# Selective scan over segments without padded columns: delta*u and the carried state made by other engines

### What does this kernel compute?

```python
def step(h, inp):
    u_t, d_t, b_t, c_t = inp
    dA = jnp.exp(d_t[..., None] * A)
    dBu = (d_t * u_t)[..., None] * b_t[:, None, :]
    h = dA * h + dBu
    y = jnp.einsum('bdn,bn->bd', h, c_t)
    return (h, y)
...
y = ys.transpose(1, 0, 2)
return y + u * D_skip
```

### What does the change do?

The segments lose their extra column: 2,048 columns are scanned, and a segment's first input becomes decay * kept state + delta*u*B at its first position, with the decay of that position left at 0 in the scan's own row. ScalarE makes the 16 first decays of a channel tile (new `first_decays`), GpSimd multiplies them with the kept state and puts the products behind delta*u, and ScalarE copies both, 272 columns, into PSUM (`move_du`, which was VectorE's). VectorE's small operation for the first column becomes a scalar_tensor_tensor that reads all its operands but B from PSUM.

```diff
-    SEG = TC + 1
...
-        du = [arena.take(TC) for _ in range(2)]
-        dA = [arena.take(HN * SEG) for _ in range(2)]
-        hb = [arena.take(HN * SEG) for _ in range(4)]
+        du = [arena.take(TC + NS) for _ in range(2)]
+        dA = [arena.take(HN * TC) for _ in range(2)]
+        hb = [arena.take(HN * TC) for _ in range(4)]
+        first_dA = [arena.take(NS) for _ in range(2)]
...
-        dbu = banks[:, 0:HN * SEG].rearrange("p (n t) -> p n t", n=HN)
-        one = banks[:, HN * SEG:HN * SEG + 1]
-        du_ps = banks[:, 5 * 512 - TC:5 * 512]
+        dbu = banks[:, 0:HN * TC].rearrange("p (n t) -> p n t", n=HN)
+        du_ps, carried_ps = bank[4][:, 0:TC], bank[4][:, TC:TC + NS]
+        du_carried_ps = bank[4][:, 0:TC + NS]
...
-                pool.tensor_tensor(du[c % 2], delta[b][:, c, :], u_t[r], ALU.mult).then_inc(sem("B_du"), 1)
+                pool.tensor_tensor(du[c % 2][:, 0:TC], delta[b][:, c, :], u_t[r], ALU.mult).then_inc(sem("B_du"), 1)
+                pool.wait_ge(sem("B_first_decays"), n + 1)
+                at_least(pool, sem("B_state_kept"), 2 * (n + 1 - NB * CI))
+                pool.tensor_tensor(du[c % 2][:, TC:TC + NS], first_dA[c % 2], state[:, b, c, :], ALU.mult)\
+                    .then_inc(sem("B_first_made"), 1)
...
+            def first_decays(q, b, c):
+
+                n = NB * CI * q + CI * b + c
+                if c in (0, HC):
+                    act.wait_ge(sem("B_delta_made"), 2 * (2 * q + b) + 1 + c // HC)
+                at_least(act, sem("B_first_made"), n - 1)
+                act.activation(first_dA[c % 2], A_neg[:, c * NS:(c + 1) * NS], ACT.Exp, scale=delta[b][:, c, 0:1])\
+                    .then_inc(sem("B_first_decays"), 1)
+
+            def move_du(q, b, c):
+
+                n = NB * CI * q + CI * b + c
+                act.wait_ge(sem("B_first_made"), n + 1)
+                act.wait_ge(sem("B_du"), n + 1)
+                at_least(act, sem("B_started"), 2 * n)
+                act.activation(du_carried_ps, du[c % 2], ACT.Copy).then_inc(sem("B_du_moved"), 1)
...
                         decays(q, b, c, h)
+                        if h == 0:
+                            move_du(q, b, c)
+                        elif c < CI - 1:
+                            first_decays(q, b, c + 1)
+                        elif not last:
+                            first_decays(*after(q, b), 0)
...
-            def move_du(q, b, c):
-
-                n = NB * CI * q + CI * b + c
-                dve.wait_ge(sem("B_du"), n + 1)
-                at_least(dve, sem("B_started"), 2 * n)
-                dve.tensor_tensor(du_ps, one.broadcast_to([P, TC]), du[c % 2], ALU.mult)\
-                    .then_inc(sem("B_du_moved"), 1)
...
                 at_least(dve, sem("B_scanned"), m)
-                at_least(dve, sem("B_state_kept"), m + 1 - 2 * NB * CI)
-                dve.tensor_tensor(dbu[:, :, 0], one.broadcast_to([P, HN]), state[:, b, c, h * HN:(h + 1) * HN],
-                                  ALU.mult).then_inc(sem("B_carried"), 1)
                 if h == 0:
                     dve.wait_ge(sem("B_du_moved"), n + 1)
-                dve.tensor_tensor(dbu[:, :, 1:SEG],
-                                  du_ps.rearrange("p (o t) -> p o t", o=1).broadcast_to([P, HN, TC]),
-                                  Brep[b][:, h * HN:(h + 1) * HN, :], ALU.mult).then_inc(sem("B_started"), 1)
+                states = slice(h * HN, (h + 1) * HN)
+                dve.scalar_tensor_tensor(out=dbu[:, :, 0], in0=Brep[b][:, states, 0], scalar=du_ps[:, 0:1],
+                                         in1=carried_ps[:, states], op0=ALU.mult, op1=ALU.add)\
+                    .then_inc(sem("B_carried"), 1)
+                dve.tensor_tensor(dbu[:, :, 1:TC],
+                                  du_ps[:, 1:TC].rearrange("p (o t) -> p o t", o=1).broadcast_to([P, HN, TC - 1]),
+                                  Brep[b][:, states, 1:TC], ALU.mult).then_inc(sem("B_started"), 1)
...
-                dve.tensor_tensor_scan(hb[(2 * c + h) % 4], dA[h], banks[:, 0:HN * SEG], 0.0, ALU.mult, ALU.add)\
+                dve.tensor_tensor_scan(hb[(2 * c + h) % 4], dA[h], banks[:, 0:HN * TC], 0.0, ALU.mult, ALU.add)\
                     .then_inc(sem("B_scanned"), 1)
```

More of the change, by code:

```diff
@@ L231, in metaformer_layer @@
         LOG_STEPS = len(LOG_SQUARES) + 2
-        B_CONSTANTS = 6 + 2 * len(LOG_SQUARES) + 1 + len(LN_CONSTANTS)
+        B_CONSTANTS = 5 + 2 * len(LOG_SQUARES) + 1 + len(LN_CONSTANTS)
         DVE_STATS = (10, 12)
@@ L592, in times_c @@
                 pool.wait_ge(sem("B_state_kept"), m + 1)
-                hv = seg(hb[(2 * c + h) % 4])[:, :, 1:SEG]
+                hv = seg(hb[(2 * c + h) % 4])
                 pool.tensor_tensor(hv, hv, Crep[b][:, h * HN:(h + 1) * HN, :], ALU.mult)\
@@ L901, in keep_state @@
                 act.wait_ge(sem("B_scanned"), m + 1)
-                act.activation(state[:, b, c, h * HN:(h + 1) * HN], seg(hb[(2 * c + h) % 4])[:, :, TC], ACT.Copy)\
+                act.activation(state[:, b, c, h * HN:(h + 1) * HN], seg(hb[(2 * c + h) % 4])[:, :, TC - 1], ACT.Copy)\
                     .then_inc(sem("B_state_kept"), 1)
@@ L909, in decays @@
                 for n in range(HN):
-                    ins = act.activation(seg(dA[h])[:, n, 1:SEG], delta[b][:, c, :], ACT.Exp,
+                    ins = act.activation(seg(dA[h])[:, n, 1:TC], delta[b][:, c, 1:TC], ACT.Exp,
                                          scale=A_neg[:, c * NS + h * HN + n:c * NS + h * HN + n + 1])
                 ins.then_inc(sem("B_decays"), 1)
+            def first_decays(q, b, c):
[11 more added lines that the diff above has]
+                act.activation(du_carried_ps, du[c % 2], ACT.Copy).then_inc(sem("B_du_moved"), 1)
             def skip(q, b, c):
@@ L1028, in _ @@
                         square(0, 0, i, k)
+                    first_decays(0, 0, 0)
             for b in range(NB):
@@ L1202, in sums @@
                         ins = pe.matmul(yT_ps[:, a * P:(a + 1) * P],
-                                        seg(hb[(2 * c + h) % 4])[:, k, 1 + a * P:1 + (a + 1) * P], ident,
+                                        seg(hb[(2 * c + h) % 4])[:, k, a * P:(a + 1) * P], ident,
                                         start=False, stop=(h == 1 and k == HN - 1 and a == TT - 1),
@@ L1500, in _ @@
             dve.memset(log_c, -LOG_LEAD * LOG_ROOT).then_inc(sem("B_set_up"), 1)
-            dve.memset(one, 1.0).then_inc(sem("B_set_up"), 1)
             for t, value in zip(ln_c, LN_CONSTANTS):
@@ L1566, in group_b @@
                         elif c < CI - 1:
-                            move_du(q, b, c + 1)
                             inputs(q, b, c + 1, 0)
                         elif not last:
-                            move_du(*after(q, b), 0)
                             inputs(*after(q, b), 0, 0)
@@ L1575, in group_b @@
                                 aggregate(*before(q, b))
-            move_du(0, 0, 0)
             inputs(0, 0, 0, 0, True)
```

### What did one profiled run look like?

The page is one execution under the profiler, slowest core; times in us unless marked ns, Lnnn a source line. Parts: engine busy times, 40 slices in busy tenths (PEclk is TensorE's granted clock), DMA queues, the critical chain, the costliest instruction groups (busy, mean ns, idle before and its releaser), DMA issues.

```text
span 6802.6 us, 83032 instructions
## 1 busy us (share of the span) xinstructions
PE 5305.6 (78%) x27178; PEld 4300.8 (63%) x27178; DVE 4929.3 (72%) x3802; ACT 3782.3 (56%) x8026; POOL 3644.7 (54%) x1871
## 2 busy tenths in 40 slices
PE   6999985767676766676666666666289999999999
PEld 5666654555555555555555555554188888888888
DVE  5666659999999999999999999997833223322332
ACT  3333337777777777777777777775023323323332
POOL 1111108888888888888888888886201111111111
PEclk9999986777777777777777777777599999999999
DMA  2222233222222223222222222221102212221220
GB/s 89 95 89 95 89 90 82 69 68 68 70 70 67 70 65 72 67 73 61 75 63 75 65 75 65 73 66 36 51 19 75 66 26 75 74 64 32 74 71 7
DMA packets 385307, 454.72 MB, mean 67 GB/s; under 512 B 30387, under 2 KB 312115, under 8 KB 384530
## 3 DMA queue, kind: packets, MB, share of 16 engines
q1 hardware_dynamic: 364946, 414.84, 21.5%
q0 software_dynamic: 20096, 36.68, 2.9%
HBM read 332.12 MB, written 122.88 MB: 67 GB/s over the span
## 4 chain that ended last, share of the span: by engine, by line
PE 28%; POOL 24%; issue 23%; DVE 9%; POOLq 1%; ACT 0%; DVEq 0%; DMA 0%; SPq 0%; ACTq 0%
POOL buffer L594 11%; POOL buffer L609 5%; PE banks L1384 4%; PE banks L1366 4%; PE banks L1386 4%; PE banks L1385 4%; PE banks L1368 4%; PE banks L1367 4%; DVE buffer L1541 3%; DVE banks L1530 3%; POOL buffer L626 2%; POOL buffer L602 2%; POOL buffer L584 2%; POOL buffer L614 2%; PE banks L1349 0%
## 5 line engine op out<-in xcount | busy, mean ns | idle before, releaser
L594 POOL TENSOR_TENSOR buffer<-buffer 128x2048 f32<-128x2048 f32 x512 | 2135.7, 4172 | 428.3 <-ACT buffer L902 426.9
L1541 DVE TENSOR_TENSOR_SCAN buffer<-buffer,banks 128x2056 f32<-128x2056 f32 x512 | 2271.2, 4436 | 53.5 <-DVE banks L1530 11.5
L1202 PE MATMUL banks<-buffer 128*128 128x128 f32 x8192 | 1536.3, 366 | 626.4 <-POOL buffer L594 625.2
L1202 PEld LDWEIGHTS banks<-buffer 128*128 128x128 f32 x8192 | 1397.2, 195 | 784.9 <-POOL buffer L594 769.3
L910 ACT ACTIVATE buffer<-buffer 128x256 f32<-128x256 f32 x4096 | 1683.6, 494 | 0.0
L1530 DVE TENSOR_TENSOR banks<-banks,buffer 128x2048 f32<-128x2048 f32 x512 | 1175.0, 2295 | 0.0
L759 POOL DMA_INDIRECT out_dram<-buffer x80 | 130.4, 1630 | 1580.1 <-DVE buffer L1818 1209.1
L1078 ACT ACTIVATE buffer<-banks,buffer 128x256 f32<-128x256 f32 (+1 forms) x640 | 296.7, 466 | 1195.4 <-PE banks L1368 1195.4
L1366 PE MATMUL banks<-buffer 128*128 128x256 f32 (+1 forms) x2560 | 713.7, 279 | 1.5 <-DVE buffer L1777 1.5
L1368 PE MATMUL banks<-buffer 128*128 128x256 f32 (+1 forms) x2560 | 713.2, 279 | 0.0
L1367 PE MATMUL banks<-buffer 128*128 128x256 f32 (+1 forms) x2560 | 712.6, 278 | 0.0
(11 more groups left out here) (206 smaller groups left out, 9155.0 us busy)
## 6 DMA issues: line engine op xcount, KB each, us to landing
buffer<-xdbl_d SPq DMA_DIRECT2D x256, 384.0 KB, 7.1
buffer<-in_w SPq DMA_DIRECT2D x64, 1024.0 KB, 7.8
z_d<-buffer SPq DMA_DIRECT2D x32, 1024.0 KB, 6.0
u_d<-buffer SPq DMA_DIRECT2D x32, 1024.0 KB, 6.6
buffer<-u_d SPq DMA_DIRECT2D x256, 128.0 KB, 2.2
buffer<-xdbl_d SPq DMA_DIRECT2D x128, 256.0 KB, 4.9
buffer<-z_d SPq DMA_DIRECT2D x256, 128.0 KB, 2.1
buffer<-in_x SPq DMA_DIRECT2D x32, 512.0 KB, 4.7
```

What stands on the lines that cost most here:

```text
L594: pool.tensor_tensor(hv, hv, Crep[b][:, h * HN:(h + 1) * HN, :], ALU.mult)\
L1202: ins = pe.matmul(yT_ps[:, a * P:(a + 1) * P], seg(hb[(2 * c + h) % 4])[:, k, 1 + a * P:1 + (a + 1) * P], ident, start=False, stop=(h == 1 ...
L1541: dve.tensor_tensor_scan(hb[(2 * c + h) % 4], dA[h], banks[:, 0:HN * SEG], 0.0, ALU.mult, ALU.add)\
```

### What were the times without the change?

| | |
|---|---|
| median of 3 runs | 6806.9 us (6801.87 to 6815.67) |
| profiled execution, its own time | 6804.34 us |
| its span in the trace | 6802.6 us |
| mean granted TensorE clock, share of full speed | 0.841 |
| VectorE busy over the span | 4929.3 us (72%) |
| ScalarE busy over the span | 3782.3 us (56%) |
| GpSimd busy over the span | 3644.7 us (54%) |
| scan L1541, 512 instructions | 2271.2 us, 4436 ns each |
| inputs L1530, 512 instructions | 1175.0 us, 2295 ns each |
| delta*u to PSUM L1513, 256 instructions | 104.3 us, 407 ns each |
| kept states to first columns L1526, 512 instructions | 86.9 us, 170 ns each |

### Did it help?

Faster: a run takes 0.55% less time than it did.

The changed kernel took 6770.7 us (median of 5, 6769.8 to 6773.7) against 6806.9 us before: ratio 0.9945, 95% interval 0.9931 to 0.9960, 36 us less. The forecast was 6763 us in a range of 6742 to 6792.

What follows compares the result with a forecast made beforehand. VectorE was taken to set stage B's pace, busy 782.59 of 800 us. Gains of 41 us (copy) and 13 us (columns) less 10 us (scalar's read) made 44 us off 6806.9 us: 6763 us, range 6742 to 6792.

Steps and rivals of the forecast that it cites:

- the third term: First-column operation on VectorE becomes a scalar_tensor_tensor: 0.02 us each charged for the scalar's read, 10 us lost.
- The copy of delta*u taken from VectorE: Stage B, VectorE's queue: dropping the copy gives 0.16 us per period, 41 us, though it looks like 104 us.
- Eight columns fewer: VectorE's scan and inputs in stage B: about 17 ns and 9 ns less, 0.05 us per period, 13 us.
- Slack for the work moved: ScalarE's copy in stage B: 3 us of slack before it is needed, some left at the group's edge.

### Why was the prediction nearly right?

The main cause of the 36 us is that VectorE, which sets the pace of the scan's stage (busy 782.59 of 800 us before, 780.51 after), has less to do and to wait for between one scan's end and the next one's start: 14.04 us per period (7.07 + 6.97) instead of 14.20 (7.18 + 7.02), and 44.9 us less from the stage's first scan to its last. The greatest part of it is the copy of delta*u that left VectorE's queue, some 37 us. The forecast (6763 us against 6770.7 measured) got the total nearly right, and two of its three terms; the third was too small, and two effects that it left out went in opposite directions. That the total came so near is in part luck: 23 us of the third term and 7 us at the stage's start were missing on one side, 17 us of a wait on the other.

In what follows the first-column operation is VectorE's small operation of 8 columns that makes the segments' first inputs, and the large operation is the one behind it that makes the rest.

- **The copy of delta*u taken from VectorE, put at 41 us and not at its busy time of 104 us: right in size.** The copy lay partly in time in which VectorE had to wait for the scan anyway. In the loop the half period with the copy lost 0.11 us: 0.03 by the shorter scan and inputs, against a first-column operation that delays them 0.07 us more, which leaves about 0.15 us, 37 us over 256 periods, for the copy's place. Giving the copy back to VectorE alone made the changed kernel 84 us slower (6855.2 us), more than that, because the new first-column operation reads the copied values and had to wait until the copy had ended: 0.53 us behind its start, where the operation before stood 0.32 us behind it. With the copy on VectorE and the first-column operation reading SBUF in its place, the half period took 7.17 us where GpSimd didn't disturb it, instead of 7.38. A price of a copy read from the kernel before holds only as long as the same instruction is its first reader.
- **Eight columns fewer, put at 13 us: right.** The scan went from 4436 to 4420 ns, the inputs from 2295 to 2281 ns: 30 ns x 512 = 15 us.
- **The scalar_tensor_tensor in place of a tensor_tensor, put at 0.02 us each, 10 us: wrong, the term was mis-sized.** The estimate took one of 80 columns with an immediate scalar, a plain number in the instruction (241 ns), for the pattern; this one reads its scalar from memory, takes 239 ns for 8 columns, and the inputs start 0.15 us behind it instead of 0.08. With a tensor_tensor in its place (the product with delta*u left out) the kernel took 6739.6 us, and the stage 32.9 us less: the term is 33 us. A better pattern stood in the same trace of the kernel before: with 512 columns a scalar_tensor_tensor took 692 ns with an immediate scalar, as a tensor_tensor did, and 752 ns (median of 384) with a scalar from memory. 60 ns x 512 would have been 31 us.
- **A wait that went away, not in the sum.** The old first-column operation waited for the scan and for the kept state, and only the second wait stood on it. The wait for the scan stood on a register instruction in front, which in the trace started 0.04 us after the scan's end and took 0.04 us, so that the operation came 0.12 us behind the scan's end. The new one for h = 1 bears the wait for the scan itself and comes 0.03 us behind. Moving the second wait of the kernel before to a place in front of the scan before, with nothing else changed, took the half period from 7.02 to 6.93 us and the kernel from 6806.7 to 6789.9 us: 17 us. This gain hid half of the term above. Turning the order of the two waits in the kernel before did little (6804.1 us): the wait for the scan stayed in front, on a semaphore instruction of 0.02 us. The Trainium skill, in Perfetto Trace Analysis, section Identifying Dependency Chains, says that an instruction that waits for several engines may have EventSemaphore instructions with further wait conditions put in front of it. The trace of that run agrees: it has one, from 2995.49 to 2995.51, between a scan that ended at 2995.45 and the operation at 2995.55.
- **The same wait for h = 0, which the change left in place.** There the new operation bears the wait for the copy, and the wait for the scan stands on a register instruction in front (0.13 us behind the scan's end). With the two turned, the operation came 0.04 us behind the scan, and the stage took 18.3 us less (6757.1 us).
- **The start of the stage, not in the sum: 7.4 us lost.** The first scan starts 41.8 us after the stage's first memset instead of 34.4. ScalarE's first decays wait 4.93 us for delta in front of work that before ran in that time, and the copy for the first scan stands behind eight decays of 3.28 us. With the copy given back to VectorE the first scan came after 39.0 us (1041.47 - 1002.47), so 2.8 of the 7.4 us go with the copy's place, and the other 4.6 with the first decays'. Another order there was not tried.
- **Slack for the work moved: right in the loop.** Apart from the start, VectorE's waits show none for ScalarE's copy; in one half period of the changed kernel's trace it ended at 2999.52, 3.4 us ahead of its use at 3002.89.

The sum of what was measured: 37 to 46 us for the copy (46 if all that is left of the stage's gain is put on it: 44.9 - 15 + 33 - 17), 15 for the columns and 17 for the wait gained; 33 for the scalar_tensor_tensor and 7 at the start lost: 29 to 38 us, against 36 measured. Only the lower end tests the sum, since the upper one takes in whatever is left.

### What carries over to other kernels?

On the engine that sets the pace, read an instruction's worth from the distance between the big operations around it with and without it, not from its busy time, and look at what will read its result afterwards. For the price of a new instruction take a row of the same operand pattern, not only of the same name. Behind a long operation, see that the wait for it stands on the next operation itself and not on a register or semaphore instruction in front of it, and have the waits that are long fulfilled stand earlier: here each such place was worth about 0.1 us, 17 to 21 us in the whole. A chain that has slack in the loop has still to be followed through the stage's first pass, in each queue's order.

### What did the runs show of the hardware that was not expected?

The first-column operation, 8 columns on VectorE, took up to 6.1 us (mean 559 ns) when both its inputs and its scalar were in SBUF and GpSimd was at work, and never more than 0.243 us with one input in PSUM; where it was caught in the timeline it ended with GpSimd's instruction (2998.87 and 2998.84). The kernel with it took 6954.8 us, 184 us above the changed one. This agrees with the Trainium skill, SBUF — State Buffer, section Who interferes with whom, by which a VectorE instruction with two SBUF inputs contends with a GpSimd one that reads SBUF. The longest was not let through by the end of the first GpSimd instruction: it ran from 3692.49 to 3698.63, four GpSimd instructions ended in that time, and it ended with the fifth (3698.60). It may be that the copy into PSUM, before and after the change, spares the large operation the same; no run had that operation read delta*u from SBUF.

The cost of a wait in front of the operation shows with register values and with constants alike. In the unrolled first group of the changed kernel the values are constants. There the first-column operation for h = 1 of the first period has a semaphore instruction with the wait for the scan in front of it, and comes 0.10 us behind its scan (1044.33 + 4.42 = 1048.75); the next one, for h = 0, bears that wait itself, while the one for the copy is fulfilled in front early, and comes 0.04 us behind (1051.37 + 4.42 = 1055.79).

```profile
1044.33 4.42 DVE L1561 TENSOR_TENSOR_SCAN buffer<-buffer,banks 128x2048 f32<-128x2048 f32 x1
1048.85 0.24 DVE L1547 SCALAR_TENSOR_TENSOR banks<-buffer,banks 128x8 f32<-128x8 f32 x1
...
1051.37 4.42 DVE L1561 TENSOR_TENSOR_SCAN buffer<-buffer,banks 128x2048 f32<-128x2048 f32 x1
1055.83 0.24 DVE L1547 SCALAR_TENSOR_TENSOR banks<-buffer,banks 128x8 f32<-128x8 f32 x1
```

GpSimd's product of scan and C became slower, from 4172 ns to 4537 ns each, though it handles the same 2,048 elements; of the operation itself all that changed is that its segments in SBUF lie 256 and not 257 columns apart. The group in the kernel before and in the changed one:

```profile
L594 POOL TENSOR_TENSOR buffer<-buffer 128x2048 f32<-128x2048 f32 x512 | 2135.7, 4172 | 428.3 <-ACT buffer L902 426.9
```

```profile
L598 POOL TENSOR_TENSOR buffer<-buffer 128x2048 f32<-128x2048 f32 x512 | 2321.5, 4537 | 159.2 <-ACT buffer L906 156.2
```

It cost no time, since GpSimd's idle time before it fell from 428 to 159 us instead, but little room is left there. It was the same in the two runs with the copy back on VectorE (4536 and 4541 ns), and 4176 ns in the run of the kernel before with the wait moved away. In the kernel before none took over 4217 ns, and in the changed one none under 4498. So it goes with the change, and most likely with the layout, but no run changed the layout alone: the cause stays open.
